# Graph convolutions that fetch one source row per node, and sum only the nodes with several edges

**Profile.** How to read it: one execution, slowest core, us unless ns; L and a number is a source line. 1 busy time by engine, 2 the same in 40 slices (tenths; PEclk the granted TensorE clock), 3 DMA queues, 4 the chain that set the end, 5 groups by cost and what they waited for, 6 DMA issues and landing times. The chain is left out here.

```text
span 4037.3 us, 64041 instructions
## 1 busy us (share of the span) xinstructions
PE 3669.2 (91%) x21424; PEld 3418.0 (85%) x21424; DVE 2472.7 (61%) x4899; ACT 1177.1 (29%) x1691; POOL 826.4 (20%) x866
## 2 busy tenths in 40 slices
PE   6999999999997886379987999996999998799999
PEld 5999999999997443159975999994999996699999
DVE  4967985178242886348863777773344443477777
ACT  2222232222221443036642222222122222222222
POOL 5620001414502000358863000004000002100000
PEclk9999999999998998689998999998999999899999
DMA  3565666446432887346665444445544444566665
GB/s 103 164 197 174 186 193 184 138 140 216 153 106 86 245 253 207 94 131 217 220 213 170 172 168 175 165 160 189 186 169 171 168 171 165 190 226 226 227 226 181
DMA packets 340445, 718.88 MB, mean 178 GB/s; under 512 B 87527, under 2 KB 140161, under 8 KB 340304
## 3 DMA queue, kind: packets, MB, share of 16 engines
q1 hardware_dynamic: 241392, 471.75, 37.8%
q10 hardware_dynamic: 67584, 155.63, 9.8%
q0 software_dynamic: 31328, 89.68, 7.2%
HBM read 445.13 MB, written 302.21 MB: 185 GB/s over the span
## 5 line engine op out<-in xcount | busy, mean ns | idle before, releaser
L650 DVE TENSOR_TENSOR fr_lo<-fr_turned_ps,fr_hi 128x768 fp32r<-128x768 f32 x158 | 150.8, 954 | 245.3 <-ACT fr_hi L998 238.9
L2545 DVE SCALAR_TENSOR_TENSOR c3a_y<-c3a_prod,dinv,next_const 128x768 f32<-128x768 f32 x79 | 80.4, 1018 | 289.3 <-PE c3a_prod L2699 289.3
L1128 PE MATMUL fr_prod<-fr_w_hi,fr_hi 128*128 128x396 f32 x948 | 257.2, 353 | 0.0
L1128 PE MATMUL fr_prod<-fr_wu_hi,fr_hi 128*128 128x396 f32 x948 | 254.6, 349 | 0.0
L1128 PE MATMUL fr_prod<-fr_w_lo,fr_hi 128*128 128x396 f32 x948 | 250.0, 345 | 0.0
L1128 PE MATMUL fr_prod<-fr_w_hi,fr_lo 128*128 128x396 f32 x948 | 249.1, 344 | 0.0
L1128 PE MATMUL fr_prod<-fr_wu_lo,fr_hi 128*128 128x396 f32 x948 | 248.6, 343 | 0.4 <-issue 0.3
L2699 PE MATMUL cv_prod<-next_w_hi,cv_hi 128*128 128x384 f32 x948 | 248.6, 343 | 0.0
L2699 PE MATMUL c3b_prod<-next_w_hi,c3b_hi 128*128 128x384 f32 x948 | 248.3, 342 | 0.0
L2699 PE MATMUL c3a_prod<-next_w_hi,c3a_hi 128*128 128x384 f32 x948 | 248.2, 342 | 0.0
L1128 PE MATMUL fr_prod<-fr_wu_hi,fr_lo 128*128 128x396 f32 x948 | 247.7, 342 | 0.0
(11 more groups left out here) (504 smaller groups left out, 8743.5 us busy)
## 6 DMA issues: line engine op xcount, KB each, us to landing
fr_ins<-in_x_dram SPq DMA_DIRECT2D x156, 384.0 KB
x<-up_x_o ACTq DMA_DIRECT2D x78, 396.5 KB
h<-fr_outs SPq DMA_DIRECT2D x78, 396.0 KB
u<-fr_outs SPq DMA_DIRECT2D x78, 396.0 KB
up_ut<-u SPq DMA_DIRECT2D x78, 396.0 KB
agg<-fr_zrow SPq DMA_DIRECT2D x78, 390.0 KB
hds_row<-x SPq DMA_DIRECT2D x78, 384.0 KB
x<-hds_x_o ACTq DMA_DIRECT2D x78, 384.0 KB
```

The costliest lines, as they stand in the source:

```text
L650: v.tensor_tensor(lo[:, s2, :, :], turned_ps[:, 0:KC, :], hi[:, s2, :, :].bitcast(F32), ALU.subtract).then_inc(split_done, 1)
L1128: made = nc.tensor.matmul(prods[s2][:, bank, 0:c1 - c0], l[:, s2, s, :], w[:, s, c0:c1], start=(s == 0 and i == 0), stop=(s == KC - 1 and ...
L2545: ec.link(dve, v.scalar_tensor_tensor(y3, p3, g["dinv"][:, bass.ds(t, 1)], c3, ALU.mult, ALU.add))
```

**Old kernel.**

- time, median of 3 (lowest to highest): 4040.64 us (4040.12 to 4041.68)
- the profiled execution: 4038.96 us, its span 4037.3 us, mean granted TensorE clock 0.964
- TensorE matmul busy (PE): 3669.2 us, 91% of the span
- TensorE weight load (PEld): 3418.0 us, 85%
- VectorE (DVE): 2472.7 us, 61%
- ScalarE (ACT): 1177.1 us, 29%
- GpSimd (POOL): 826.4 us, 20%
- DMA: 718.88 MB, mean 178 GB/s

**Task.**

```python
x = _layernorm(x + L0(x, edge_index, ...))          # two attention layers and a dense update
x = _layernorm(x + L1(x, ..., src, dst))            # attention with 12 heads
x = _layernorm(x + L2(x, edge_index, W, b))         # one graph convolution
x = _layernorm(x + L3(x, W1, b1, W2, b2, edge_index))   # relu(convolution), convolution

def gcn_conv(x, W, b, src, dst, n_nodes):
    # src, dst: the edges, with one more self-loop added for each node
    h = x @ W
    deg = segment_sum(ones_like(dst), dst)
    dinv = where(deg > 0, rsqrt(deg), 0.0)
    msgs = h[src] * (dinv[src] * dinv[dst])[:, None]
    return segment_sum(msgs, dst) + b
```

**Patch.** Per node the kernel now also keeps `one_i`, an index that is the source of its only edge where it has just one that isn't a self-loop, N + node where it has several, and out of range where it has none. The index comes from two more planes of the one-hot products that count the edges. A second list holds only the edges of nodes with several, in 6 chunks that are unrolled and more in pairs behind a condition. The tables x2 and x3 have 2N rows; their second halves are set to zero in the first pass, and `multi_sum` writes the sums there. `conv_pass` fetches one row per node by `one_i` with an indirect DMA for each tile, in place of the rows of `agg`. Rows are kept multiplied by 1/sqrt(degree), so the factor of the source is in the row already, and the residual is multiplied by sqrt(degree). The table h3 is gone: the second half of layer 3 uses x2 again.

In the diff below the two new functions are shown as added lines alone; they stand in the place of `gather_sum` and of `dense_pass`.

```diff
-    x2 = dram("x2", (N, D))
-    x3 = dram("x3", (N, D))
-    h3 = dram("h3", (N, D))
+    packed2 = dram("packed2", ((NC + 2) * P, 2))
+    x2 = dram("x2", (2 * N, D))
+    x3 = dram("x3", (2 * N, D))
...
-        g["rows"] = sb("rows", [P, RING, D])
-        heads_pass(nc, g, a, x1, agg, x2)
+        heads_pass(nc, g, a, x1, agg, x2[0:N, :])
...
-        gather_sum(nc, g, "l2", x2, D, 0, agg, ahead=(a["L2_gnn_W"], a["L2_gnn_b"]))
-        dense_pass(nc, g, "cv2", "conv", a, x3, row=x2, agg=agg, res=x2)
-        gather_sum(nc, g, "l3a", x3, D, 0, agg, ahead=(a["L3_gnn_W1"], a["L3_gnn_b1"]))
-        dense_pass(nc, g, "c3a", "conv", a, h3, row=x3, agg=agg)
-        gather_sum(nc, g, "l3b", h3, D, 0, agg, ahead=(a["L3_gnn_W2"], a["L3_gnn_b2"]))
-        dense_pass(nc, g, "c3b", "conv", a, out, row=h3, agg=agg, res=x3)
+        multi_sum(nc, g, "l2", x2, a["L2_gnn_W"], a["L2_gnn_b"])
+        conv_pass(nc, g, "cv", x2, x3[0:N, :], res=x2)
+        multi_sum(nc, g, "l3a", x3, a["L3_gnn_W1"], a["L3_gnn_b1"])
+        conv_pass(nc, g, "c3a", x3, x2[0:N, :])
+        multi_sum(nc, g, "l3b", x2, a["L3_gnn_W2"], a["L3_gnn_b2"])
+        conv_pass(nc, g, "c3b", x2, out, res=x3, last=True)
...
+                if 8 <= t < 8 + NT:
+                    n = rows_of(t - 8)
+                    sp.dma_start(tile_rows(x2[N:2 * N, :], t - 8).rearrange("n (a f) -> n a f", a=2),
+                                 zrow[0:n, 0:HALF].unsqueeze(1).to_broadcast([n, 2, HALF])).then_inc(zeros, 16)
+                if T + 4 - NT <= t < T + 4:
+                    n = rows_of(t - (T + 4 - NT))
+                    sp.dma_start(tile_rows(x3[N:2 * N, :], t - (T + 4 - NT)).rearrange("n (a f) -> n a f", a=2),
+                                 zrow[0:n, 0:HALF].unsqueeze(1).to_broadcast([n, 2, HALF])).then_inc(zeros, 16)
...
-            sp.wait_ge(zeros, 16 * NT)
+            sp.wait_ge(zeros, 48 * NT)
...
+            pool.wait_ge(padded2, 16)
+            pool.wait_ge(ranks2, 1)
+            for c in range(SC):
+                pool.wait_ge(turned, AT_R2 + 4 + c // 2)
+                nc.gpsimd.indirect_dma_start(packed2, bass.IndirectOffsetOnAxis(ap=pt["rank2_i"][:, c:c + 1], axis=0),
+                                             pt["rec2"][:, c, :], None, bounds_check=bound, oob_is_err=False).then_inc(packs2, 16)
...
-                hi4 = pt["hi_hot"][:, i % 2, :].rearrange("p (c k t) -> p c k t", c=HC, k=2)
+                hi4 = pt["hi_hot"][:, i % 2, :].rearrange("p (c k t) -> p c k t", c=HC, k=4)
                 v.tensor_tensor(lo3, pt["lo_f"][:, cols].unsqueeze(2).to_broadcast([EP, HC, P]), iota_p, ALU.is_equal).then_inc(hots, 1)
                 link(v.tensor_tensor(hi4[:, :, 0, :], pt["hi_f"][:, cols].unsqueeze(2).to_broadcast([EP, HC, NT]), iota_t, ALU.is_equal))
+                v.tensor_tensor(hi4[:, :, 2, :], hi4[:, :, 0, :], pt["src_hi"][:, cols].unsqueeze(2).to_broadcast([EP, HC, NT]),
+                                ALU.mult).then_inc(hots, 1)
+                v.tensor_tensor(hi4[:, :, 3, :], hi4[:, :, 0, :], pt["src_lo"][:, cols].unsqueeze(2).to_broadcast([EP, HC, NT]),
+                                ALU.mult).then_inc(hots, 1)
...
+            link(v.tensor_tensor(pt["tmp_n"][:, :], pt["deg"][:, :], g["own1"][:, :], ALU.subtract))
+            link(v.tensor_scalar(pt["tmp_n"][:, :], pt["tmp_n"][:, :], 1.0, None, ALU.is_equal))
+            link(v.scalar_tensor_tensor(pt["one_f"][:, :], pa[:, 2 * NT:3 * NT], float(P), pt["node"][:, :], ALU.mult, ALU.subtract))
+            link(v.tensor_tensor(pt["one_f"][:, :], pa[:, 3 * NT:4 * NT], pt["one_f"][:, :], ALU.add))
+            link(v.tensor_scalar(pt["one_f"][:, :], pt["one_f"][:, :], -float(N), None, ALU.add))
+            link(v.tensor_tensor(pt["one_f"][:, :], pt["one_f"][:, :], pt["tmp_n"][:, :], ALU.mult))
+            link(v.tensor_tensor(pt["one_f"][:, :], pt["one_f"][:, :], pt["node"][:, :], ALU.add))
+            link(v.tensor_scalar(pt["one_f"][:, :], pt["one_f"][:, :], float(N - FAR), None, ALU.add))
+            link(v.tensor_tensor(pt["one_f"][:, :], pt["one_f"][:, :], g["has_in"][:, :], ALU.mult))
+            link(v.tensor_scalar(pt["one_f"][:, :], pt["one_f"][:, :], float(FAR), None, ALU.add))
+            link(v.tensor_copy(g["one_i"][:, :], pt["one_f"][:, :]))
...
+            multi = pt["s2f"]
+            bg.to(AT_R2)
+            link(v.tensor_copy(multi[:, :], f3[:, 0, :]))
+            link(v.tensor_copy(multi[:, 0:1], g["cont_f"][:, 0:1]))
+            link(v.tensor_scalar(pt["s2b"][:, :], pt["is_last"][:, :], -1.0, 1.0, ALU.mult, ALU.add))
+            link(v.tensor_tensor(multi[:, :], multi[:, :], pt["s2b"][:, :], ALU.max))
+            link(v.tensor_scalar(pt["s2b"][:, :], dst, float(FAR), None, ALU.is_lt))
...
-                pe.wait_ge(hots, 2 * (i + 1))
+                pe.wait_ge(hots, 4 * (i + 1))
...
+                    made = nc.tensor.matmul(pa[:, 0:4 * NT], pt["lo_hot"][:, i % 2, c * P:(c + 1) * P],
+                                            pt["hi_hot"][:, i % 2, c * 4 * NT:(c + 1) * 4 * NT],
...
-                dve.wait_ge(shifted, t * 2 + 1)
+                dve.wait_ge(shifted, t * 3 + 1)
+                v.tensor_tensor(rstd[:, s2, :], rstd[:, s2, :], g["dinv"][:, bass.ds(t, 1)], ALU.mult).then_inc(shifted, 1)
+                dve.wait_ge(shifted, t * 3 + 2)
                 v.scalar_tensor_tensor(shift[:, s2, :], mv[:, s2, 0:1], -1.0, rstd[:, s2, :], ALU.mult, ALU.mult).then_inc(shifted, 1)
...
+def multi_sum(nc, g, tag, table, weights, bias):
...
+        rows = sb("rows", [P, S2, D])
+        scrap = sb("scrap", [P, 3])
+        sel, car = sb("sel", [P, S2, P]), sb("car", [P, S2, P])
+        sums = sb("sums", [P, S2, D])
...
+        w_st = sb("w_st", [P, KC, D])
...
+        @block.sync
+        def _(sp):
+            for s in range(KC):
+                sp.dma_start(w_st[:, s, :], weights[s * P:(s + 1) * P, :]).then_inc(w_in[s], 16)
+            sp.dma_start(g["w_const"][:, :], bias.partition_broadcast(P)).then_inc(c_in, 16)
+            sp.wait_ge(c_in, 16)
+        @block.gpsimd
+        def _(pool):
+            def fetch(index, into, done):
+                nc.gpsimd.indirect_dma_start(into, None, table, bass.IndirectOffsetOnAxis(ap=index, axis=0),
+                                             bounds_check=2 * N - 1, oob_is_err=False).then_inc(done, 16)
+            def store(index, j, done):
+                nc.gpsimd.indirect_dma_start(table, bass.IndirectOffsetOnAxis(ap=index, axis=0), sums[:, j, :], None,
+                                             bounds_check=2 * N - 1, oob_is_err=False).then_inc(done, 16)
+            pool.wait_ge(cleared, 1)
+            for c in range(S2):
+                fetch(g["src2_i"][:, c:c + 1], rows[:, c, :], arrived[c])
+            for c in range(S2):
+                pool.wait_ge(kept, c + 1)
+                store(g["put2_i"][:, c:c + 1], c, put)
+            pool.wait_ge(put, 16 * S2)
...
+            rest_pairs(pool, rest)
...
+        @block.vector
+        def _(dve):
+            v = nc.vector
+            v.memset(rows[:, :, :], 0.0).then_inc(cleared, 1)
+            def pick(c, b, done):
+                v.scalar_tensor_tensor(sel[:, b, :], g["iota"][:, :], g["seg_end2"][:, c], g["upper"][:, :],
+                                       ALU.is_le, ALU.mult).then_inc(done, 1)
+                v.tensor_scalar(car[:, b, :], g["iota"][:, :], g["carry_end2"][:, c], g["last_lane"][:, :],
+                                ALU.is_le, ALU.mult).then_inc(done, 1)
+            for c in range(S2):
+                pick(slice(c, c + 1), c, ready)
+            for s in range(KC):
+                dve.wait_ge(w_rounded, s + 1)
+                v.tensor_tensor(g["w_lo"][:, s, :], w_st[:, s, :], g["w_hi"][:, s, :].bitcast(F32), ALU.subtract).then_inc(w_split, 1)
...
+        @block.scalar
+        def _(act):
+            def keep(j, b, done):
+                nc.scalar.activation(sums[:, j, :].rearrange("p (a f) -> p a f", a=2), ps[b][:, :, 0:HALF], ACT.Copy).then_inc(done, 1)
+            def round_(s):
+                act.wait_ge(w_in[s], 16)
+                nc.scalar.activation(g["w_hi"][:, s, :], w_st[:, s, :], ACT.Copy).then_inc(w_rounded, 1)
+            for c in range(S2):
+                act.wait_ge(summed, c + 1)
+                keep(c, c % 2, kept)
+                if c < KC - 1:
+                    round_(c)
+            for s in range(min(S2, KC - 1), KC):
+                round_(s)
...
+        @block.tensor
+        def _(pe):
+            def add_up(slot, b, s, before, kept_by, done):
+                for a in range(2):
+                    made = nc.tensor.matmul(ps[b][:, a, 0:HALF], sel[:, s, :], rows[:, slot, a * HALF:(a + 1) * HALF],
+                                            start=True, stop=before is None)
+                if before is not None:
+                    if kept_by is not None:
+                        pe.wait_ge(*kept_by)
+                    for a in range(2):
```

(228 more changed lines are left out.)

556 lines of the change are left out of this document (137 added, 419 removed).

**Estimate beforehand.** It took TensorE to bound the dense parts and a serial per-chunk chain the gaps ahead of them; 4040.6 - 105 + 18 = 3954 us, range 3915 to 4000, faster at 0.93.

**After the run.** The kernel now needs 2.4% less time.

| | before | after |
|---|---|---|
| time, median (lowest to highest) | 4041.16 us (4040.12 to 4044.33) | 3946.64 us (3945.02 to 3948.37) |
| span of the profiled execution | 4037.3 us | 3946.3 us |
| ratio, 95% interval | | 0.9763 (0.975 to 0.9775) |

A forecast was written before the change was run, and what follows sets the result against it.

The forecast's parts named there:

- Fourteen chunks are worth 44 us a gap: Gap ahead of each convolution: 14 chunks fewer at 3.1 us, a serial matmul, copy and carry-matmul chain, take 44 us off.
- The clear ahead of the first fetch costs about 4 us: Gap ahead of each convolution: clearing the buffer of rows before the first fetch adds about 4 us to the chain.
- The dense part's first tile starts about 5 us later: Start of each dense part: the first tile waits for a clear and an indirect fetch, about 5 us more.
- Net 35 us a gap, 105 us in all: Three convolution gaps: 44 us off less the added clear and later first tile, net 35 us each, 105 us off.
- The per-tile fetch hides: Dense part: one indirect fetch per 6.9 us tile, on idle GpSimd under a full TensorE, should cost nothing.
- the forecast's strongest way to a slower kernel: Per-tile fetch or added zeroing sets the pace: 1.5 us on 237 tiles, 355 us back, near 4300 us; slower 0.05.
- The added one-hot products cost about 15 us: First pass: two more products in ten steps, 20 x 0.98 us on busy VectorE, little hidden, about 15 us.
- Lists, zeroing and the factor of the heads pass cost perhaps 3 us: List making, 61 MB zeroing over 158 tiles and one tiny heads-pass operation a tile add perhaps 3 us.
- the cost: Time given back outside the convolution gaps, one-hot products plus lists, zeroing and heads-pass factor: 18 us in all.

**Why the forecast was right in direction and in the price of a chunk, and where it was off.**

**The main cause.** Ahead of each of the three convolutions stands a sum over chunks of 128 edges, and the change takes 14 of its 20 chunks out. A chunk is eight matmuls of TensorE, 2.58 us when nothing waits, and the dense product cannot start before the sums are done. The three gaps ahead of the dense parts shrink from 99.9, 99.3 and 98.1 us to 58.7, 58.2 and 56.0 us, 124.4 us in all, and TensorE is busy in them for 57.8 us in place of 174.3, 116.5 us less. With 12 chunks that hold no edges put back into each gap, the kernel took 4058.0 us for 3946.6, and the gain over the 4041.2 us of before was gone. Each empty chunk cost 3.1 us. So it is the number of chunks that counts, and the rows that they move don't matter, for the last gap then moved 96 GB/s and was nearly as long as the old one at 224 GB/s (97.2 us for 98.1). Where the empty chunks ran undisturbed TensorE was busy for 11.78 of 11.80 us: most of a chunk's price is its matmuls, and some 0.5 us of the 3.1 is waits. That a chunk with cheaper matmuls would be shorter follows from these rows; no run tried it.

**Point by point.**

- *Fourteen chunks are worth 44 us a gap, at 3.1 us each, as a serial chain of matmul, copy and carry matmul beside a TensorE that is half idle.* The worth is right: the chunks took 62.45 us before and 17.0 after, 45.5 less, in the last gap. The account of the chain is not. TensorE was busy for 57.8 of 98 us over the whole gap, but within the sum it was busy for 54.8 of 62.45 us. The copy (0.81 us) hides beside the next chunk's matmuls, and what paces the chain is TensorE's own matmuls. The price came out right because it was read as time per chunk, whatever fills it.
- *The clear ahead of the first fetch costs about 4 us.* The clear took 3.9 us, and the fetch came 4.9 us later. But the forecast took the rest of the gap as fixed. The fetch, once issued, had its rows at TensorE in 5.1 us in the last gap where it had needed 7.5 (in the three gaps 5.1 to 6.3 us for 7.2 to 7.6). With the clear taken out of the second and third gap the fetch went out 5.0 us earlier and took 7.3 us again, and the gaps shrank by only 3.6 and 3.1 us. So the clear costs some 3 to 4 us, not 5, net of what the wait gives back; the same gap differs by 1 or 2 us from trace to trace, so it is no finer.
- *The dense part's first tile starts about 5 us later.* It did, by 4.3 us (10.4 us from the first load to the joined tile, for 6.1): a clear of 128x3072 numbers on GpSimd took 2.66 us, then came an indirect fetch that took 6.6 us from issue to use.
- *Net 35 us a gap, 105 us in all.* It was 41 to 42, and 124.4 in all. The forecast missed the faster fetch (2.4 us) and 3.2 us between the last sum and the first load of the dense part (5.9 us for 9.1), and was 1.5 us low on the chunks. What shortens that end is not settled.
- *The per-tile fetch hides.* Right: the dense parts took 547 us before and after. With each fetch made twice they still took 547 us. This was the forecast's strongest way to a slower kernel, at 4300 us, and there was room for another fetch of the same size.
- *The added one-hot products cost about 15 us.* Right: without them the first half of the first pass took 606.3 us for 621.6. VectorE paced those tiles: the steps were 8.7 us apart before the change and 10.4 after, for two products of 0.98 us.
- *Lists, zeroing and the factor of the heads pass cost perhaps 3 us.* This is the term that was mis-sized. The stages outside the gaps and the dense parts lost 34.5 us, of which the one-hot products are 15.3; the other 19 us stand against the 3. Zeroing is not in it: twice the zeros left the kernel at 3945.9 us. The factor of the heads pass is, with about 4 us: without it the pass took 313.3 us, with it 315.3 to 319.3 (314.0 before the change). TensorE had been busy for 313.7 of those 314.0 us, and waited 3.0 of 319.0 us for VectorE after the change. A sum of busy times had hidden this. VectorE was busy for 273.4 of 310 us there and now for 284.6 of 315, but its tile holds a chain of small operations with waits between them, and 0.16 us more with one more wait comes out as some 0.05 us in each of the 79 tiles. Some 5 us are in the first half of the first pass outside the products, with list making on VectorE in the same tiles the likeliest place, not tested by itself. Another 5 us are in the set-up (first product at 81.1 us for 76.1, and at 79.4 to 82.5 in the other kernels that share the added set-up). There VectorE does six more small operations, about 2 us; the rest came with a later arrival of small loads. The second padding write is not the cause, as moving it away left the first product at 81.7 us. What is stays open.

The two errors, gaps 19 us better than forecast (124 for 105) and the cost 16 us higher (34.5 for 18), nearly cancel. That is why 3954 us came within 8 us of 3946.6; the sum was closer than its parts, and that is luck. (The difference of the two profiled spans, 91.0 us, is 3.5 us less than that of the medians.)

With empty chunks a store still held GpSimd for 0.98 us. The Trainium skill, page "DMA: Bandwidth & Descriptors", section "Anatomy of one DMA — SWDGE (gpsimd) path", puts a fixed part of about 2 us on a transfer whatever its size. No run here isolates that part, for TensorE's matmuls set the price of a chunk. The fetch's own row is 1.00 us long and its rows are used 5.1 to 7.6 us after its start. The Trainium skill, page "Perfetto Trace Analysis", section "DMA Instruction — SWDGE (GPSIMD)", says that such a row ends when the descriptors are made and not when the data has moved; the trace agrees.

**What to carry to other kernels.**

Where a short stage stands between two full ones, count its steps and price one: taking steps away pays by the step, and what they carry may not matter. Then look at what fills a step. The average over a stage can hide it: TensorE was busy for 59% of the gap, but for 88% of the sum and for all of an undisturbed chunk. An operation per tile is free on an engine whose tile has slack in one piece (GpSimd, 1.3 us busy in 6.9), and not on one whose slack is cut up by waits (VectorE, 88% busy in the heads pass, where an operation of 0.16 us made the tiles some 0.05 us longer on average). And what a delay costs is read at the far end: the clear put the fetch back by 5 us and the gap's end by 3 to 4.

**What the runs showed of the hardware beyond the forecast.**

- An indirect fetch of 128 rows issued within 1 us of the 2.3 MB load of the weights took 7.2 to 7.6 us to its first use (five gaps in two kernels), and 5.1 to 6.5 us when it was issued 5.7 to 6.2 us after the load's start (19 gaps in seven kernels). The load is the likely reason; no run changed it alone.
- Four f32 matmuls of 128x384 after one another took TensorE 1.29 us at granted clock 1.00, and the eight of a chunk 2.58 us, with rows to sum or without.
- Another 61 MB of zeros, written beside the loads and stores of the first pass, cost nothing that could be measured (3945.9 us for 3946.6).
- The same heads pass took 315.3 to 319.3 us in six kernels that have it in the same form, so that a difference of a few us in one stage of one trace is not yet an effect.
